# A decoder layer with 16 experts: cross-attention keys stacked in another order, and all slots of the experts as one set of 79 tiles

## The diff under test

The second half of the keys (`f = 1`) is stacked at iteration 16 of ScalarE's loop, not 6, and by SyncE after the second query block. The zeros of `kstack` are written behind the first half's stacking instead of ahead of it. The two batches of slots become one set: a later stage fills what room the earlier left in an expert's last tile and opens new tiles behind. So there are (8192 + 16 x 127) / 128 = 79 tiles in place of 63 + 31. They are loaded by a table: each tile's place in the order is worked out on VectorE, tiles that the last chunk can't touch come first (33 of them at least), the table goes to DRAM by an indirect write of GpSimd and comes back by a load, and SyncE reads the tile numbers into registers, four at a time, to address each load. The chain that finds the last chunk's slots is split, so that some of it is done ahead; the places in `WORK` of the last chunk's steps, the scatters and the sums are moved. The last den of the attention is spread after the first tiles' loads.

```diff
-STACKED_AT = (3, 6)
+STACKED_AT = (3, 16)
...
-BATCHES = 2
-TOKEN_TILES = (GATE_FIRST, TILES - GATE_FIRST)
-FIRST_TOKEN = (0, GATE_FIRST)
-SLOT_TILES = tuple((n * P * TOPK + EXPERTS * (P - 1)) // P for n in TOKEN_TILES)
-FIRST_SLOT = (0, SLOT_TILES[0])
-ALL_SLOTS = sum(SLOT_TILES)
+SLOT_TILES = (SEQ * TOPK + EXPERTS * (P - 1)) // P
...
+def full_tiles(tokens):
+    return -(-(tokens * TOPK - EXPERTS * (P - 1)) // P)
...
+FULL_FIRST = full_tiles(GATE_FIRST * P)
+EARLY_TOKENS = STAGE_TILES[0]
+EARLY_DONE = max(most_tiles(EARLY_TOKENS * P), FULL_FIRST + EXPERTS)
+KNOWN_OWNERS = GATE_FIRST * TOPK
...
-WORK = mixed("s" * 7 + "e" * 30 + "see" * 9 + "e" * 46, _shared, _expert)
+WORK = mixed("s" * 6 + "e" * 13 + "se" * 10 + "e" * 56, _shared, _expert)
...
-        LAST = {6: ("proj", 0), 8: ("proj", 1), 10: ("proj", 2), 12: ("proj", 3), 16: ("x2T", 0), 17: ("x2T", 1),
-                20: ("logits", 0), 29: ("rank", 0)}
+        LAST = {3: ("proj", 0), 4: ("proj", 1), 5: ("proj", 2), 6: ("proj", 3), 10: ("x2T", 0), 11: ("x2T", 1),
+                13: ("logits", 0), 18: ("rank", 0)}
...
-        COMBINE_AT = {84 + (9 * t) // 4: t for t in range(GATE_FIRST)}
-        SCATTER_AT = {37 + 2 * k: divmod(k, TPC) for k in range(TOPK * TPC)}
+        COMBINE_AT = {70 + (21 * t) // 10: t for t in range(GATE_FIRST)}
+        SCATTER_AT = {21 + (11 * k) // 8: divmod(k, TPC) for k in range(TOPK * TPC)}
...
-                stack_keys(sp, f, 0)
+                if f == 0:
+                    stack_keys(sp, f, 0)
+                    clear_keys()
...
+                    if c == 1 and f == 0:
+                        stack_keys(sp, 1, 0)
...
+            def load_order(k):
+                sp.wait_ge(order_written, 16 * (k + 1))
+                sp.dma_start(order_row[0:1, k, :, :], order_d[k].rearrange("(o t) w -> o t w", o=1)[:, 0:LISTED, :]).then_inc(order_in, 16)
...
+                _, got = nc.values_load_multi_w_load_instructions(
+                    order_row[0:1, 0, v:v + n, 1], engines=[mybir.EngineType.SP], min_val=0, max_val=SLOT_TILES - 1,
+                    skip_runtime_bounds_check_because="the order is a permutation of the tiles")
...
             def load_tile(i):
                 kind, v = WORK[i]
                 if kind == "expert":
...
+                    if v % EXPERT_LOAD == 0 and v:
+                        name_tiles(v)
+                    if v == 0:
+                        for stage in range(STAGES - 1):
+                            all_sorted(stage)
+                    if v == FULL_FIRST:
+                        all_sorted(STAGES - 1)
                     if v >= X_SLOTS:
                         sp.wait_ge(y_stored[v % Y_SLOTS], 16 * ((v - X_SLOTS) // Y_SLOTS + 1))
-                    at = v - FIRST_SLOT[b]
-                    sp.dma_start(x_in[:, v % X_SLOTS, :], sorted_d[b][at * P:(at + 1) * P, :]
-                                 ).then_inc(ld_in[v % X_SLOTS], 16)
+                    sp.dma_start(x_in[:, v % X_SLOTS, :],
+                                 sorted_d.rearrange("(t p) n -> t p n", p=P)[bass.ds(tile_at[v], 1), :, :]
+                                 .rearrange("o p n -> (o p) n")).then_inc(ld_in[v % X_SLOTS], 16)
...
-                if s == STEPS - 2:
-                    for i in range(LOADED_EARLY):
-                        load_tile(i)
+                if s == STEPS - 3:
+                    load_order(0)
+                if s == STEPS - 1:
+                    name_tiles(0)
...
             move_den(CHUNKS * GROUPS - 1)
+            for i in range(LOADED_NOW):
+                load_tile(i)
+            spread_den(CHUNKS * GROUPS - 1)
+            for i in range(LOADED_NOW, LOADED_EARLY):
+                load_tile(i)
...
                     if COMBINE_AT[i + 3] == 0:
-                        all_given(SLOT_TILES[0])
+                        all_given(EARLY_DONE)
+                    if COMBINE_AT[i + 3] == EARLY_TOKENS:
+                        all_given(most_tiles(GATE_FIRST * P))
...
+            def write_order(k):
+                pool.wait_ge(order_ready, k + 1)
+                pool.indirect_dma_start(out=order_d[k][:, :], out_offset=bass.IndirectOffsetOnAxis(ap=position[:, 0:1], axis=0),
+                                        in_=place[:, :], in_offset=None).then_inc(order_written, 16)
...
                     if at == 42:
-                        tile_owners(0)
+                        order_tiles()
+                        tile_owners(STAGES - 1)
+                        prepare_last()
```

More of the change, by code:

```diff
@@ L88, in mixed @@
     return [("shared", next(shared)) if kind == "s" else ("expert", next(expert)) for kind in pattern]
-_shared, _expert = iter(range(TILES)), iter(range(ALL_SLOTS))
-WORK = mixed("s" * 7 + "e" * 30 + "see" * 9 + "e" * 46, _shared, _expert)
+_shared, _expert = iter(range(TILES)), iter(range(SLOT_TILES))
+WORK = mixed("s" * 6 + "e" * 13 + "se" * 10 + "e" * 56, _shared, _expert)
 X_SLOTS = 12
@@ L100 @@
 LOADED_EARLY = 14
+LOADED_NOW = WORK.index(("expert", 2)) + 1
 R3 = -(-(5 * 1024 + DK * KEYS + 3 * DK * DIM) // 8) * 8
@@ L112, in buffer @@
     return (G + 1) % GROUPS
-assert max(SLOT_TILES) <= P and X_SLOTS % Y_SLOTS == 0
-assert len(WORK) == TILES + ALL_SLOTS
+assert SLOT_TILES <= LISTED <= P and X_SLOTS % Y_SLOTS == 0
+assert len(WORK) == TILES + SLOT_TILES and KNOWN_OWNERS % EXPERT_LOAD == 0
 assert LASTK > 0 and REST * TPC <= CHUNK and UNITS == PER_STEP * KT
@@ L130, in decoder_layer @@
         qparts_d = nc.dram_tensor("qparts_d", (LEVELS, DIM, SEQ), F32).ap()
-        sorted_d = [nc.dram_tensor(f"sorted_d{b}", (SLOT_TILES[b] * P, ROW), F32).ap() for b in range(BATCHES)]
-        given_d = [nc.dram_tensor(f"given_d{b}", (TOKEN_TILES[0] * P * TOPK + X_SLOTS * P, DIM), F32).ap()
-                   for b in range(BATCHES)]
+        sorted_d = nc.dram_tensor("sorted_d", (SLOT_TILES * P, ROW), F32).ap()
+        given_d = nc.dram_tensor("given_d", (SEQ * TOPK + X_SLOTS * P, DIM), F32).ap()
+        order_d = [nc.dram_tensor(f"order_d{n}", (P, 2), I32).ap() for n in range(2)]
         ones_d = nc.dram_tensor("ones_d", (P, P), F32).ap()
@@ L257, in decoder_layer @@
         rank = sb("rank", [P, STAGE_TILES[0] + 1, EXPERTS])
-        over = sb("over", [P, SLOT_TILES[0], EXPERTS])
-        who = sb("who", [P, 2, SLOT_TILES[0]])
+        over = sb("over", [P, 2 * STAGE_TILES[0], EXPERTS])
+        order_row = sb("order_row", [P, 2, LISTED, 2], I32)
+        last_of, part_of_last, match, missing, kept = (
+            sb(name, [P, EXPERTS]) for name in ("last_of", "part_of_last", "match", "missing", "kept"))
+        order_work = sb("order_work", [P, 16])
         tiles_of, ends, start, count, reach = (
@@ L419, in decoder_layer @@
                 LOADS_AT[KT * G + kt] = e
-        CLEARS = [(b, at, min(X_SLOTS, SLOT_TILES[b] - at)) for b in range(BATCHES)
-                  for at in range(0, SLOT_TILES[b], X_SLOTS)]
+        CLEARS = [(at, min(X_SLOTS, SLOT_TILES - at)) for at in range(0, SLOT_TILES, X_SLOTS)]
         KEY_ORDER = ([(0, 0), (1, 0), (0, 1), (1, 1), (0, 2), (0, 3), (1, 2), (1, 3)]
@@ L470, in _, with clear_keys @@
             sp.wait_ge(ctx_ready, 1)
[L471 to L477, removed]
+            def clear_keys():
+                for side in range(SIDES):
+                    row = HALF * side + MROW
+                    sp.dma_start(kstack[row:row + 1, :, :].bitcast(F32).rearrange("o h n -> o (h n)"),
+                                 ones_d.rearrange("(o a) b -> o (a b)", o=1)[:, 0:KW]).then_inc(k_stacked, 16)
+                    sp.dma_start(kstack[HALF * side + SROWS:HALF * side + MROW, :, :].bitcast(F32).rearrange("r h n -> r (h n)"),
+                                 zeros_d.rearrange("(o a) b -> o (a b)", o=1)[:, 0:KW].broadcast_to([MROW - SROWS, KW])
+                                 ).then_inc(k_cleared, 16)
             for f in range(DK):
@@ L580, in clear_sorted, with name_tiles, all_sorted @@
             def clear_sorted(n):
-                b, at, w = CLEARS[n]
-                sp.dma_start(sorted_d[b][at * P:(at + w) * P, :].rearrange("(k p) n -> p k n", p=P),
+                at, w = CLEARS[n]
+                sp.dma_start(sorted_d[at * P:(at + w) * P, :].rearrange("(k p) n -> p k n", p=P),
                              x_in[:, 0:w, :]).then_inc(sorted_cleared, 16)
+            def load_order(k):
+                sp.wait_ge(order_written, 16 * (k + 1))
+                sp.dma_start(order_row[0:1, k, :, :], order_d[k].rearrange("(o t) w -> o t w", o=1)[:, 0:LISTED, :]).then_inc(order_in, 16)
+            tile_at = {}
+            def name_tiles(v):
+                n = min(EXPERT_LOAD, SLOT_TILES - v)
+                sp.wait_ge(order_in, 16)
+                _, got = nc.values_load_multi_w_load_instructions(
+                    order_row[0:1, 0, v:v + n, 1], engines=[mybir.EngineType.SP], min_val=0, max_val=SLOT_TILES - 1,
+                    skip_runtime_bounds_check_because="the order is a permutation of the tiles")
```

(91 more changed lines are left out.)

108 lines of the change are left out of this document (60 added, 48 removed).

## The program it belongs to

```python
x = layernorm(x + linear_attention(x))            # 8 heads of 64, 2048 tokens, 256 features
x = layernorm(x + cross_attention(x, ctx))        # 16 heads of 16, 1601 keys, softmax over the keys
# then the experts: 16 of them, 4 for each token
probs = softmax(xf @ gate_w.T)
top_w, top_idx = top_k(probs, 4)
top_w = top_w / sum(top_w)
combine = zeros((T, 16)).at[rows, top_idx].set(top_w)
act = silu(einsum("td,ehd->teh", xf, w1)) * einsum("td,ehd->teh", xf, w3)
eout = einsum("teh,edh->ted", act, w2)
moe_out = einsum("ted,te->td", eout, combine)
shared = silu(xf @ sw1.T) * (xf @ sw3.T) @ sw2.T
x = layernorm(x + moe_out + shared)
```

## Where the time went without the edit

| what | before |
| --- | --- |
| median of 3 runs | 1001.82 us (999.75 to 1007.38) |
| the profiled execution, its own time | 1003.01 us |
| its span in the profile | 1001.2 us |
| TensorE matmul busy | 933.2 us (93%) |
| TensorE weight load busy | 517.1 us |
| VectorE busy | 729.2 us (73%) |
| ScalarE busy | 654.5 us (65%) |
| GpSimd busy | 294.4 us (29%) |
| HBM read, written | 52.45 MB, 43.35 MB |
| chain that ended last: PE, DVE, DMA | 74%, 12%, 7% |

### One profiled run, no edit

The page is one execution under the profiler, slowest core; times in us unless marked ns, Lnnn a source line. Parts: engine busy times, 40 slices in busy tenths (PEclk is TensorE's granted clock), DMA queues, the critical chain, the costliest instruction groups (busy, mean ns, idle before and its releaser), DMA issues.

```text
span 1001.2 us, 19203 instructions
## 1 busy us (share of the span) xinstructions
PE 933.2 (93%) x6875; PEld 517.1 (52%) x6875; DVE 729.2 (73%) x1176; ACT 654.5 (65%) x1412; POOL 294.4 (29%) x361
## 2 busy tenths in 40 slices
PE   8999979889999999999999999989899899999880
PEld 3455745534444444444444444444443788887660
DVE  2105768989999998889998989989890446443785
ACT  1223233238888888888888888877789367667560
POOL 1007646620000000110000200034436056776574
PEclk9999979969999999999999999999999999999995
DMA  9107893110435142001100000013434345445873
GB/s 329 55 0 128 139 150 104 64 65 3 141 117 153 29 146 67 24 13 24 29 21 16 23 24 12 25 46 105 129 118 154 80 128 160 149 150 176 274 256 143
DMA packets 75076, 99.29 MB, mean 99 GB/s; under 512 B 16044, under 2 KB 57260, under 8 KB 74922
## 3 DMA queue, kind: packets, MB, share of 16 engines
q1 hardware_dynamic: 66648, 74.30, 26.9%
q0 software_dynamic: 7584, 20.79, 5.4%
q10 hardware_dynamic: 752, 2.98, 1.9%
HBM read 52.45 MB, written 43.35 MB: 96 GB/s over the span
## 4 chain that ended last, share of the span: by engine, by line
PE 74%; DVE 12%; DMA 7%; issue 3%; ACT 2%; POOL 1%; SPq 1%; ACTq 0%; POOLq 0%; DVEq 0%
PE psum L1261 18%; PE psum L1169 15%; PE psum L1247 8%; DVE mpart L1567 8%; PE psum L1414 7%; PE psum L1432 4%; PE psum L1096 3%; PE psum L1063 2%; PE psum L1119 2%; DMA kparts_d<-region 2%; PE psum L1188 2%; PE psum L1375 2%; PE psum L1221 2%; PE psum L1283 1%; DMA x_in<-sorted_d 1%
## 5 line engine op out<-in xcount | busy, mean ns | idle before, releaser
L1015 ACT ACTIVATE region<-psum 128x512 f32<-128x512 f32 (+1 forms) x832 | 448.6, 612 | 97.8 <-PE psum L1247 83.3
L1567 DVE TENSOR_REDUCE mpart<-psum 128x2 f32<-128x1024 f32 x384 | 462.0, 1222 | 33.4 <-PE psum L1169 29.1
L1261 PE MATMUL psum<-region 128*32 128x256 f32 (+1 forms) x3120 | 249.2, 391 | 1.8
L1169 PE MATMUL psum<-kstack,qstack 63*128 63x512 f32 (+1 forms) x1024 | 214.7, 447 | 13.0 <-DVE mpart L1567 12.6
L1169 PEld LDWEIGHTS psum<-kstack,qstack 63*128 63x128 f32 x1024 | 89.6, 187 | 183.8 <-issue 128.8
L1247 PE MATMUL psum<-qstack,kstack 64*128 64x512 f32 (+1 forms) x832 | 174.6, 409 | 1.0 <-DMA qstack<-max_d 1.0
L1247 PEld LDWEIGHTS psum<-qstack,kstack 64*128 64x128 f32 (+1 forms) x832 | 111.4, 182 | 16.0 <-ACT region L1015 11.9
L1261 PEld LDWEIGHTS psum<-region 128*32 128x32 f32 (+1 forms) x3120 | 62.0, 108 | 110.7 <-issue 78.9
L744 POOL DMA_INDIRECT given_d<-y_out,x_in x94 | 94.8, 1009 | 76.2 <-ACT y_out L995 65.1
L794 POOL TENSOR_TENSOR attnT<-num_c,den_c 128x512 f32<-128x512 f32 x7 | 9.0, 1280 | 329.6 <-DMA den_c<-den_d 329.6
L1816 DVE SCALAR_TENSOR_TENSOR silu_h<-tanh_h,psum 128x128 f32<-128x128 f32 x110 | 31.5, 286 | 102.1 <-ACT tanh_h L981 101.2
(11 more groups left out here) (196 smaller groups left out, 976.8 us busy)
## 6 DMA issues: line engine op xcount, KB each, us to landing
x_in<-sorted_d SPq DMA_DIRECT2D x94, 129.0 KB, 2.3
sorted_d<-x_in SPq DMA_DIRECT2D x7, 1548.0 KB, 7.4
given<-given_d SPq DMA_DIRECT2D x16, 512.0 KB, 5.0
qstack<-qparts_d SPq DMA_DIRECT2D x96, 64.0 KB, 2.3
qparts_d<-region SPq DMA_DIRECT2D x8, 512.0 KB, 2.8
kparts_d<-region SPq DMA_DIRECT2D x4, 800.5 KB, 16.4
kstack<-kparts_d SPq DMA_DIRECT2D x6, 400.2 KB, 13.2
kstack<-kparts_d ACTq DMA_DIRECT2D x6, 400.2 KB, 14.9
```

The source lines that it names most:

```text
L1015: act.activation(prob[0:rows_of, s % 3, j, :], ring(n)[0:rows_of], ACT.Exp).then_inc(ring_read, 1)
L1169: mm = pe.matmul(bank(unit_bank(u) + side)[:, at * w:(at + 1) * w], qstack[rows_of, buffer(G), p, t * P:(t + 1) * P], kstack[rows_of, g * ...
L1261: mm = pe.matmul(bank(NUM_BANK)[VW * j:VW * (j + 1), q], vals[0:r, g, kt, j, :], prob[0:r, s % 3, j, q], start=(kt == 0 and half == 0), st ...
L1567: dve.tensor_reduce(mpart[:, G % 2, qt, :, p, n], both, X, ALU.max).then_inc(max_read, 1)
```

## A guess before measuring

TensorE was taken to bound the kernel at both places of the change. Keys 7 us plus tiles 24.3 us make 31.3 us, 1001.8 to 970.5; with 1 to 5 us of possible waits, 972 us was predicted, range 963 to 984 us.

## On the chip

Run time went down by 2.3%.

The changed kernel takes 979.95 us (978.15 to 984.02, 4 runs), the kernel before beside it 1003.82 us. The ratio is 0.9772 with a 95% interval of 0.9744 to 0.9799, so 23 us less (20 to 26). The forecast was 972 us; its range, 963 to 984 us, holds the time, but the gain is 8 us short of the sum of 31.3 us.

What follows compares the result with a forecast made beforehand.

Steps and rivals of the forecast that it cites:

- Keys: Front loop: without TensorE's 5.6 us stop, about 6.3 us of idle time and 1 us of clock gained, 7 us.
- Tiles: Last part: 15 fewer expert tiles, all on the path, at a pitch of 1.62 us each, gain 24.3 us.
- What comes back: Last part: waits of 1 to 5 us, as the last chunk's scatters must land before the 34th expert tile.
- The attention's end: End of attention: may gain a little, unsized, as SyncE no longer holds the last num and den behind the sort.
- SyncE as the new limit: Expert tile loads: at 2.3 us each SyncE sets the pitch, adding 55 us, about 1025 us; slower by over 1%: 0.03.

Runs made afterwards that it cites:

- run 16: Not a label: "In the run 16 scatters, 10 gives" counts 16 scatters in the run of the changed kernel itself, 979.95 us, ratio 0.9772 to the kernel before.

## Afterwards

### Why the prediction was right, and what it sized wrongly

The change makes the kernel 23 us faster. The main cause is the smaller number of expert tiles, 79 in place of 94: giving the 15 tiles back to the changed kernel, empty, brought it from 979.95 to 1002.78 us, so they are worth 22 us. The keys stacked later are worth 6 us: alone, on the kernel before, they took it from 1004.49 to 997.84 us. The new form of the last part takes back 5.5 us of this, the difference between these two kernels of 94 tiles each, 0.9993 against 0.9938 of the kernel before. These three come from the same three comparisons with the kernel before and so add up to the 23 us by construction; each is uncertain by about 3 us.

*Keys: forecast 7 us, measured 6.2 us (3.6 to 8.8).* The steps held: ScalarE's queue no longer stands at iteration 6, TensorE's stop of 5.6 us near 122 us is gone, the granted clock stays at 1.00 where it had fallen to 0.50, the first matmul of the attention's scores comes 8.9 us sooner, and 7.4 us of that reach the attention's end. The later waiter for the keys' write costs almost nothing, though that write now takes 30 us and not 20. The Trainium skill, "TensorE: Matmul & The Clock Gate", Part 1 (The HAM clock gate), says that the throttled clock is the default state and that activity releases it. By that a removed stop gives back more than its length, and the trace agrees, with a mean of 0.50 in the 6 us after the old stop and 1.00 there now.

*Tiles: forecast 15 x 1.62 = 24.3 us, measured 22 us, about 3 either way.* The pitch is the right price, as TensorE works through these tiles without a gap wherever rows arrive in time. The 2 us that remain lie inside the interval. The sums may hold some of them: with 15 tiles more ahead of them there were 6.5 us of excess behind tile 60, not 12.4, but also 3.0 us more up to tile 32.

*What comes back: forecast 1 to 5 us, with 1.5 us in the stated time, measured 5.5 us (about 3 either way).* The gain falls 8 us short of keys and tiles together (7 + 24.3 = 31.3 us); the other 3 us are 2 of tiles and 1 of keys. So this is the term that was mis-sized in the stated 972 us. The prediction named GpSimd's scatters before the 34th expert tile, and there the stop is: 4.8 us more than the pitch between tiles 32 and 60, where the kernel before had none. It put GpSimd's work at 16 scatters and some 13 gives in 33 us but gave it no duration: at the 1.28 us from one issue to the next that the changed kernel shows, 16 scatters and 13 gives are 37 us, not 33. In the run 16 scatters, 10 gives and the marks between them filled 37 us, and GpSimd was behind. It had been as full before (of 51 us it waited 2.1 for rows), with TensorE never idle there; what changed is that the first tile that needs the last scatter now has place 49 of the order and not 79. Sending the scatters where nobody waits for them moved the stop to the next tiles and left the time at 982.35 us (0.9784 of the kernel before, where the changed kernel has 0.9772). Leaving them out, and with them both GpSimd's work and their traffic, removed TensorE's stop between 855 and 865 us, while the time, 979.1 us (0.9778), showed no clear gain.

*The attention's end: forecast "may gain a little", in fact a little lost.* SyncE does hand on the last result sooner, 10.0 us behind the attention's end and not 15.3 us, as the prediction had it. But the last projection was moved from place 6 to place 3 of the order, so fewer shared tiles stand ahead of it to fill the time; five kernels with this order waited 4.7 to 7.3 us for the result. Before it was 0.4 us, with 2.8 us more just ahead of it, where VectorE waited for the last den that SyncE moved late and TensorE waited for VectorE: 3.2 us in all. That second stop is gone, as the forecast had it, and the longer wait is more than it was. The stretch holds the larger part of what came back: with the tiles given back, the new form had 7.1 us more excess up to tile 32 than the old with the same keys, 3.8 us more between tiles 32 and 60, and 5.8 us less behind. Three more shared tiles ahead of the projection were no remedy: the wait fell only to 3.3 us and the kernel became 8.9 us slower, since all behind them ran later into the expert tiles' need of the scatters (a wait of 7.8 us there). The time bought by the shorter chain was already spent on letting the last chunk's rows reach the 34th expert tile.

*SyncE as the new limit: forecast as the strongest way to 1025 us, not seen.* Reading the tile numbers and forming the addresses didn't slow the tiles: the 12 tiles from the 33rd on follow at 1.65 us each. SyncE issued three such loads in 1.41 us and the next nine, with two reads of four tile numbers among them, in 6.47 us, so 0.72 us each where the forecast feared 2.3.

What stays open: how much of the measured time each of the two stops costs, that about the attention's end and that at the 34th expert tile, as leaving out the last chunk's scatters, or spreading the last den ahead of the first loads (978.87 us), gave no difference beyond intervals of 0.3 to 0.4% either way; what the table's second write costs, behind which loads landed late in every kernel that has it, and which no run leaves out; and whether the slower tail of the sums can be had back by placing them later.

### What to carry to other kernels

Price removed work by the pitch of the stretch it leaves, but then add up, with durations, what every other engine must finish before the next dependence, for less work on one engine is less cover for every chain beside it. Here GpSimd's queue was full around its 16 scatters before and after; it cost nothing while the first tile that needed them stood at place 79, and a stop when that tile stood at place 49. And before filling a wait by moving steps later, look at what those steps feed: three tiles put ahead of a wait of 4.7 us shortened it by 1.4 us and made the kernel 8.9 us longer.

### What the runs showed of the hardware

Stops of TensorE show twice, once as idle time and once in the clock: after the 4.7 us wait the four matmuls of one tile took 1.71 us, a few tiles later 0.86 us, and the same 1.71 us followed the longest wait, 7.8 us, of the kernel with the steps three tiles later. A stop of 2.6 us (859.7 to 862.3 us) was enough for it: the granted clock was 0.87 in the 1.7 us behind it, 0.51 from 864 to 867 us and 1.00 after that.

GpSimd's indirect DMAs of 128 rows, scatters and gives alike, followed each other every 1.28 us where nothing was waited for (0.97 us busy and 0.30 us between), and so did the write of a table of 128 rows of 8 bytes. One landed 2.4 us after its issue where the queue was short, and 5.97 and 6.05 us behind the write of that table. The load that SyncE issued 0.7 to 1.9 us after that write took 4.5 to 6.7 us to land in six kernels, in place of the 2.4 us that is the median of these loads in the changed kernel. That the write is the cause isn't shown: a give took 6.05 us in the changed kernel at 928 us too, with the sums' loads beside it and no table.

The write of the keys' second half, two pieces of 800 KB, took 20 us beside the first half's stacking and 30 us when the zeros (two writes that landed 19 and 36 us after their issue) were put beside it as well, at almost no cost in time, since its waiter came later.
